# Quantised attention: the values' products moved behind the first scores product two slots later, and four byte buffers

## The diff under test

For quantised attention alone: the values' product of slot n-2 is issued between the two scores products of slot n; before, that of slot n-1 was issued after both of them. The steps that follow the end of a head group's half (copy of the outputs, sums, denominators, normalising) move one third of a slot later, to stay behind the values' product. The byte buffers become four in place of two, and a clip waits for the exponential four pairs back in place of two. The score banks (two pairs) and `probs` (two slots) stay as they are.

```diff
--- before.py
+++ after.py
@@ -378,6 +378,7 @@
     def own_order(has_next, finish):
 
         places = 3 * per_group
+        late = 1 if quantised else 0
         plan = {}
 
         def put(n, place, step_):
@@ -389,13 +390,14 @@
         for place, step_ in staggered(1, 1, 0) + (staggered(3 * (HGS // 2 * per_group) + 1, 0, 1) if has_next else []):
             put(0, place, step_)
         for (g, half), n in last_slot.items():
-            put(n + 1, 2, ("raw", g, half))
+            at = lambda place, step_: put(n + (place + late) // 3, (place + late) % 3, step_)
+            at(5, ("raw", g, half))
             if has_next and n == len(slots) - 1:
                 break
-            put(n + 2, 2, ("sums", g, half))
-            put(n + 3, 1, ("den_wide", g, half))
-            put(n + 4, 2 if quantised else 1, ("normal", g, half))
-            put(n + 5 if quantised else n + 4, 0 if quantised else 1, ("scaled", g, half))
+            at(8, ("sums", g, half))
+            at(10, ("den_wide", g, half))
+            at(14 if quantised else 13, ("normal", g, half))
+            at(15 if quantised else 13, ("scaled", g, half))
         for g in range(HGS):
             target, nx = (g + 1) % HGS, (g + 1) // HGS
             jobs = first_pass(target) if maxed and (not nx or has_next) else []
@@ -419,10 +421,11 @@
         for n in range(len(slots) + 6):
             live = n < len(slots)
             order += [("scores", n, 0)] if live else []
+            order += [("values", n - 2)] if late and 0 <= n - 2 < len(slots) else []
             order += plan.get(3 * n, [])
             order += [("scores", n, 1)] if live else []
             order += plan.get(3 * n + 1, [])
-            order += [("values", n - 1)] if 0 < n <= len(slots) else []
+            order += [("values", n - 1)] if not late and 0 < n <= len(slots) else []
             order += plan.get(3 * n + 2, [])
         return order
 
@@ -484,7 +487,7 @@
         probs = sb("probs", [P, 2, 2, 2, GROUP])
         parts = sb("parts", [P, PARTS, SEQ], BF16)
         if quantised:
-            levels = sb("levels", [P, 2, 2, GROUP], U8)
+            levels = sb("levels", [P, 4, 2, GROUP], U8)
             byte_room = sb("byte_room", [P, GROUP], U8)
         raws = HALVES if cross else 1
         raw_out = sb("raw_out", [P, raws, GROUP])
@@ -814,7 +817,7 @@
                             dst = probs[0:k_rows, n % 2, pair, :, off:GROUP]
                             if quantised:
                                 act.wait_ge(scores_read, e + 1)
-                                nc.scalar.activation(dst, levels[:, e % 2, :, :], ACT.Exp, bias=quant[:, 4:5], scale=scale).then_inc(probs_ready, 1)
+                                nc.scalar.activation(dst, levels[:, e % 4, :, :], ACT.Exp, bias=quant[:, 4:5], scale=scale).then_inc(probs_ready, 1)
                             else:
                                 act.wait_ge(scores_ready, e + 1)
                                 nc.scalar.activation(dst, s_ps[0:k_rows, 2 * (e % 2):2 * (e % 2) + 2, off:GROUP], ACT.Exp,
@@ -926,9 +929,9 @@
                             _, n, pair = step_
                             e = 2 * n + pair
                             dve.wait_ge(scores_ready, e + 1)
-                            if e >= 2:
-                                dve.wait_ge(probs_ready, e - 1)
-                            ts(levels[:, e % 2, :, :], s_ps[:, 2 * (e % 2):2 * (e % 2) + 2, :], 0.0, QMAX, ALU.max, ALU.min).then_inc(scores_read, 1)
+                            if e >= 4:
+                                dve.wait_ge(probs_ready, e - 3)
+                            ts(levels[:, e % 4, :, :], s_ps[:, 2 * (e % 2):2 * (e % 2) + 2, :], 0.0, QMAX, ALU.max, ALU.min).then_inc(scores_read, 1)
                         elif kind == "out":
                             _, j, c = step_
                             part = x_of(b_before, j, c)
```

## The computation

```python
H, D = 16, 16                                   # heads and their width
q, k, v = fake_quant(x) @ W_qkv.T + b_qkv       # split in heads
scores = (q @ k.T) * D ** -0.5
scores = fake_quant(scores, s_attn, zp_attn)    # 256 levels: clip to 0..255 and round
probs = softmax(scores)
out = fake_quant(probs @ v) @ W_proj.T + b_proj

def fake_quant(x, scale, zero_point):
    q = round(clip(x / scale + zero_point, 0, 255))
    return (q - zero_point) * scale
```

## Where the time went without the edit

| | |
|---|---|
| Time, median of 3 runs (lowest to highest) | 9979.79 us (9964.44 to 9982.89) |
| Profiled execution: own time / span | 9957.48 us / 9955.7 us |
| Busy, share of the span: PE / DVE / ACT / POOL | 83% / 58% / 43% / 20% |
| Clips (`levels`, line 931) x512 | 607.3 us, 1219 ns each; starts from 140.0 to 1125.7 us |
| Exponentials (line 817) x512 | 612.7 us, 1233 ns each |

### One profiled run, no edit

How to read it: one execution, slowest core, us unless ns; L and a number is a source line. 1 busy time by engine, 2 the same in 40 slices (tenths; PEclk the granted TensorE clock), 3 DMA queues, 4 the chain that set the end, 5 groups by cost and what they waited for, 6 DMA issues and landing times. The chain is left out here.

```text
span 9955.7 us, 124873 instructions
## 1 busy us (share of the span) xinstructions
PE 8306.8 (83%) x45430; PEld 4746.8 (48%) x45542; DVE 5790.7 (58%) x10909; ACT 4320.6 (43%) x7440; POOL 2035.4 (20%) x1786
## 2 busy tenths in 40 slices
PE   4888577995889879998999689888978689989998
PEld 1222145663333336655664345445434344458888
DVE  6777543014767736634652678875644366657776
ACT  3666422111555546623641467764312144444443
POOL 1111110220110101101100135433000011127776
PEclk8888775995999989999999799888978699989999
DMA  3222043121221200000000000000000123236665
GB/s 70 42 43 43 20 73 93 56 77 24 42 43 24 43 24 1 1 4 20 1 4 0 15 1 1 1 1 5 7 6 1 26 47 60 49 121 195 196 191 176
DMA packets 221122, 459.77 MB, mean 46 GB/s; under 512 B 51536, under 2 KB 87097, under 8 KB 219255
## 3 DMA queue, kind: packets, MB, share of 16 engines
q1 hardware_dynamic: 152935, 236.72, 11.7%
q0 software_dynamic: 67584, 215.02, 7.4%
HBM read 366.63 MB, written 71.33 MB: 44 GB/s over the span
## 5 line engine op out<-in xcount | busy, mean ns | idle before, releaser
L820 ACT ACTIVATE probs<-scores 128x1024 f32<-128x1024 f32 (+4 forms) x960 | 868.1, 937 | 878.2 <-PE scores L697 625.2
L909 DVE TENSOR_REDUCE row_max<-ring 128x1 f32<-128x512 f32 (+3 forms) x1792 | 1024.4, 625 | 241.6 <-PE ring L671 217.4
L697 PE MATMUL scores<-query_stack,key_stack 99*128 99x512 bf16 (+3 forms) x2816 | 843.8, 390 | 169.5 <-DVE levels L931 77.4
L3962 POOL DMA_INDIRECT r_got<-in_L_ffn_tables,r_index x768 | 785.3, 1023 | 451.7 <-DVE r_index L4258 201.5
L717 PE MATMUL outputs<-probs,head_values 128*32 128x512 f32 (+3 forms) x5632 | 776.2, 626 | 102.9 <-ACT probs L817 100.5
L817 ACT ACTIVATE probs<-levels,quant 128x1024 f32<-128x1024 uint8 x512 | 612.7, 1233 | 329.9 <-DVE levels L931 327.3
L931 DVE TENSOR_SCALAR levels<-scores 128x1024 uint8<-128x1024 f32 x512 | 607.3, 1219 | 179.5 <-PE scores L697 147.4
L671 PE MATMUL ring<-key_stack,query_stack 96*128 96x512 bf16 (+3 forms) x1792 | 606.7, 381 | 61.7 <-DMA key_stack<-normed_parts 38.6
L3780 DVE TENSOR_TENSOR_SCAN ssm_pre<-ssm_pre,added 128x1024 f32<-128x1024 f32 x256 | 570.9, 2270 | 32.0 <-ACT ssm_pre L3738 32.0
L697 PEld LDWEIGHTS scores<-query_stack,key_stack 99*128 99x128 bf16 x2816 | 255.6, 103 | 684.8 <-DVE levels L931 275.8
L3715 PE MATMUL state_sums<-term,constants 128*128 128x512 f32 x1024 | 494.6, 606 | 43.5 <-POOL term L3746 34.5
(11 more groups left out here) (695 smaller groups left out, 16176.6 us busy)
## 6 DMA issues: line engine op xcount, KB each, us to landing
joined_heads<-heads_out SPq DMA_DIRECT2D x512, 32.0 KB, 2.0
expert_w<-in_L_ffn_w SPq DMA_DIRECT2D x16, 1024.0 KB, 6.9
quant_parts<-parts SPq DMA_DIRECT2D x48, 256.0 KB, 5.3
query_stack<-quant_parts SPq DMA_DIRECT2D x48, 256.0 KB, 8.7
key_stack<-quant_parts SPq DMA_DIRECT2D x48, 256.0 KB, 8.1
query_stack<-cross_parts SPq DMA_DIRECT2D x48, 256.0 KB, 8.3
normed_parts<-parts SPq DMA_DIRECT2D x48, 256.0 KB, 5.3
query_stack<-normed_parts SPq DMA_DIRECT2D x48, 256.0 KB, 8.5
```

The lines of the kernel that those rows point to most:

```text
L697: last = nc.tensor.matmul(out[:, off:GROUP], keys, q_stack[0:rows, h, half * GROUP + off:(half + 1) * GROUP], start=True, stop=not edge)
L820: nc.scalar.activation(dst, s_ps[0:k_rows, 2 * (e % 2):2 * (e % 2) + 2, off:GROUP], ACT.Exp, scale=scale).then_inc(probs_ready, 1)
L909: nc.vector.reduce_max(row_max[:, i, qt, at:at + 1], src[:, 0:cols], AX.X).then_inc(ring_read, 1)
L3962: nc.gpsimd.indirect_dma_start(out=got[:, k % GOT_ROWS, :], out_offset=None, in_=io["L3_ffn_tables"], in_offset=bass.IndirectOffsetOnAxis( ...
```

## A guess before measuring

No engine was taken as full; a ring of dependences in the first block set the pace. Byte-buffer waits of 31.4 us plus 98 us of score waits gave 130 us: 9980 - 130 = 9850 us, range 9795 to 9920 us.

## On the chip

The kernel now needs 0.74% less time.

| | before | changed |
|---|---|---|
| Time, median of 7 runs (lowest to highest) | 9967.34 us (9942.85 to 9982.89) | 9900.52 us (9880.04 to 9908.18) |
| Ratio | | 0.9926, 95% interval [0.9913, 0.9939] |
| Span of the profiled execution | 9955.7 us | 9898.7 us |
| Start of the first to start of the last clip | 139.95 to 1125.71 us | 137.27 to 1045.61 us |
| Granted clock in that stretch | 0.88 | 0.90 |

The change is worth 0.74%, 74 us of 9967 by the ratio (61 to 87 by its interval) and 67 us by the medians. From the first clip of slot 0 to the first clip of slot 255 the attention block took 984.6 us before and 907.2 us after: 77.4 us. So the gain lies in the block, the only part that the edit touches.

A forecast was written before the change was run, and what follows sets the result against it.

The forecast's parts named there:

- a ring of dependences: First block: values' product waits for its slot's last exponential, then next scores, clip and exponential follow; 3.07 us a slot.
- TensorE's wait for exponentials: At the values' product in the first block: 100.5 us, to nearly vanish since exponentials ended about a slot earlier.
- the 31.4 us at the byte buffers: VectorE's wait before clips whose byte buffer the exponential still reads; four byte buffers were to remove all 31.4 us.
- The gain per slot: First block, slots without other work: 3.07 to about 2.5 us, VectorE's own pace; 0.57 us times 256 slots, 146 us.
- The second sum, from idle time: VectorE's idle time in the first block: 31.4 us plus 98 us of waits for scores would go, 130 us.
- Two thirds of the 147.4 us: VectorE's waits before clips for scores, 147.4 us in all; about two thirds, 98 us, were to go.
- The way to the other side: Slot n's exponential needs slot n-2's values' product, now behind slot n's scores; 0.2 us lost per slot, about 10030 us.

## Review

### Why the prediction was right in direction and range, and too high in its gain

The forecast was 9850 us, 130 us less, with a range of 9795 to 9920 us; measured were 9900.52 us, 67 us less by the medians and 74 us by the ratio 0.9926 [0.9913, 0.9939]. That is in the range, 20 us from its slow end, with little over half of the forecast gain.

**The main cause.** The values' product no longer waits for the exponential that has just ended, with the next scores product behind it: TensorE's wait there fell from 100.5 to 15.4 us, and moving the product gave 50.0 of the 77.4 us that the block of clips became shorter (984.6 to 907.2 us). Together with the four byte buffers it opens two rings of waits of almost the same length: one through the values' product, one through a byte buffer that the exponential must have read before the clip can fill it again. Before, a slot (one tile of 128 keys against 512 queries of four heads) without other work, quiet for short, took 2.70 us, the ring from one values' product over scores, clip and two exponentials to the one two slots later (5.39 us). With four buffers alone that ring stayed, and the block saved 8.6 of 984.6 us. With the new order and two buffers the ring of clip and exponential through one byte buffer set 2.66 us a quiet slot, and the block saved 54.7 us, 32.9 of them in the two slots behind each scaling of a half's outputs and not in quiet ones. With both it saved 77.4 us, and quiet slots run at VectorE's and ScalarE's own pace of 2.29 us. With four buffers and only the followers of the values' product (the copy of the outputs, sums, denominators, normalising) moved, it saved 27.4 us. So of the 77.4 us, in the sequence buffers, followers, product, 8.6 belong to the first, 18.8 to the second, and 50.0 to moving the product itself; taken in another sequence the shares differ, since the rings overlap.

**That a ring of dependences sets the pace: right.** TensorE's wait for exponentials, of which 100.5 us should nearly vanish, fell to 15.4 us, and 28.7 of the 31.4 us at the byte buffers went.

**The gain per slot, 3.07 to 2.5 us, times 256 (146 us): neither factor held.** The 3.07 us came from two slots between 562.86 and 569.00 us, and the first of these values' products took 1.82 us where others take 1.06. The stretches of a microsecond there (length, busy time of the five engines, then the granted clock, third from the end of the line), read afterwards from the kernel before:

```profile
561.00:562.00 1.00, 1.00 (x7) 0.41 (x4) 0.32 (x1) 0.71 (x2) 0.00 (x0) 0.51 1.12 135
562.00:563.00 1.00, 1.00 (x7) 0.16 (x9) 0.88 (x1) 0.66 (x1) 0.00 (x0) 0.50 1.05 117
563.00:564.00 1.00, 1.00 (x8) 0.06 (x6) 1.00 (x2) 0.56 (x1) 0.00 (x0) 0.50 1.05 131
564.00:565.00 1.00, 1.00 (x6) 0.21 (x3) 0.47 (x1) 1.00 (x2) 0.00 (x0) 0.78 1.12 121
565.00:566.00 1.00, 0.79 (x8) 0.24 (x9) 0.74 (x1) 0.81 (x1) 0.00 (x0) 1.00 1.09 139
```

The pair of slots began at half clock. Elsewhere a quiet slot took 2.68 us. The pace after was better than forecast, 2.29 us in place of 2.5, so that a quiet slot gained 0.39 us, not 0.57. And it is not 256 slots: 112 reach that pace. Those 112 took 371.3 us before and 256.3 us after, a saving of 115.0 us. The other 143 became 37.6 us longer, in part because a step that moved one slot later took its cost along: the fifth slot of the eight behind a half's end, with the scaling of the outputs, went from 4.49 to 5.03 us where no output product stands beside it, and the slot behind it in the last two groups of eight from 4.41 to 2.3. Slots with projections, where one projection alone holds TensorE for 1.9 us, gained nothing (180.0 to 182.5 us).

**The second sum, from idle time, which gave the 130 us: right kind, one term twice too large.** Two thirds of the 147.4 us that VectorE waited for scores, 98 us, were to go; 50.7 went. The sum held one wait of 28.7 us ahead of the block's first clip, which nothing in the change can touch, and waits behind projections and at batch ends, which stayed. With the measured 50.7 and 28.7 in place of 98 and 31.4, the same sum gives 79.4 us, close to the block's 77.4.

**The way to the other side** was that exponentials wait for the values' product, now behind the scores. It exists and is small: ScalarE stood still for 10.6 us for it, against 2.2 before.

**The clock** was not in the forecast. It made the pace before look slower than it was, and it costs both kernels some 40 us, but it does not make the difference between them. With repeated scores products in TensorE's pauses the block took 866.8 us in the new order and 944.7 us in the old, one profile each, and the distance was 77.9 us, as without. The Trainium skill says, in "TensorE: Matmul & The Clock Gate", Part 1, that the array's clock passes a gate set by how busy the engine has recently been, and that the throttled state is the default. This case's trace agrees with the first: 0.50 was granted from late in a pause of 2.71 us on, and 1.00 again 6.8 us later, with TensorE at work for all but the first half microsecond of them. The second no run here tests. The same page, under "HAM oscillation", warns of waits that throttle the engine again and again; here the wait was for VectorE, not for a transfer, and filling it took the values' products at half clock from 52 to 11 of 256 in the old order and from 32 to 6 in the new.

What stays open: why the stretches at half clock fall behind some pauses and not behind others of the same length, how much of the 54.7 us that the new order with two buffers saved is clock, since its pauses were not filled, and how large the gain of the kernel with repeated products is over many executions; it was executed once.

### What to carry to other kernels

Look for every ring of waits through a stage and work out the length of each before removing one: here two rings of 2.70 and 2.66 us a slot stood side by side, the four buffers alone gave 8.6 us, the new order alone 54.7 with quiet slots still at 2.66, and only both together reached the engines' pace. Read the pace of a loop from the distribution of all its turns, not from one pair in a timeline, and look at the granted clock of the rows that you multiply. Count the turns that the new pace can reach, since the turns that hold other work keep their length.

### What the runs showed of the hardware that was not expected

- A pause of 2.71 us of TensorE, in which VectorE worked on, cost 2.6 us behind it: 6.8 us at half clock, around which two slots took 3.98 and 3.20 us (means of three batches), where with the pause filled they took 2.32 and 2.26. Eight repeated matmuls of 512 columns in each of seven pauses a batch, 224 in all, went with 40 of 907 us less in the changed kernel's block.
- Clips that stand back to back start every 1.14 us, although each is shown as 1.22 us long: eleven of them took 12.66 us. Their busy time fell from 607.3 to 600.1 us by that overlap alone, with the same work.
- The rest of the kernel, untouched by any edit, differed by up to 63 us between profiled executions (8954 to 9016 us), yet what one profile shows of the block agrees with the ratios of 7 to 10 executions: 8.6 us saved with the four buffers alone against a ratio of 0.9991 (9 us), 27.4 with the followers moved as well against 0.9976 (24 us), 54.7 with the new order and two buffers against 0.9951 (49 us), 77.4 with the whole change against 0.9926 (74 us).
